# Splitting 125-partition transfers into 112 and 13, and a deeper ring of gathered expert rows

## The edit

Transfers between DRAM and 125 partitions of SBUF are issued in two parts, partitions 0 to 111 and 112 to 124, each adding 16 to the semaphore, so that every wait on them counts in 32. Bias rows are broadcast to 128 partitions and not 125. The ring of gathered expert rows has six slots in layer 0 (the two new ones lie in RB) and eight in layer 1, and its semaphores are kept for each layer.

```diff
+EVEN = 112
+BOTH = 32
+YRING = (6, 8)
...
+def spread(eng, dst, src, sem):
+
+    eng.dma_start(dst[0:EVEN], src[0:EVEN]).then_inc(sem, BOTH // 2)
+    eng.dma_start(dst[EVEN:R], src[EVEN:R]).then_inc(sem, BOTH // 2)
...
         def y_slot(layer, n):
 
+            s = n % YRING[layer]
             if layer == 1:
-                at = B3 + (n % 4) * D
+                at = B3 + s * D
+            elif s >= 4:
+                return rbf[0:R, (s - 4) * D:(s - 3) * D]
             elif n < 12:
-                at = B1 + (6 + n % 4) * D
+                at = B1 + (6 + s) * D
             else:
-                at = (PTO, PTO + D, B1 + 8 * D, B1 + 9 * D)[n % 4]
+                at = (PTO, PTO + D, B1 + 8 * D, B1 + 9 * D)[s]
             return F[0:R, at:at + D]
...
-                    sp.dma_start(WH[0:R, u.place % 2, 0:NT * AC].bitcast(F32).rearrange("p (j d) -> p j d", d=AC),
-                                 at_rows[:, :, c * AC:(c + 1) * AC]).then_inc(wc_full[u.place % 2], 16)
+                    spread(sp, WH[0:R, u.place % 2, 0:NT * AC].bitcast(F32).rearrange("p (j d) -> p j d", d=AC),
+                           at_rows[:, :, c * AC:(c + 1) * AC], wc_full[u.place % 2])
...
-                sp.dma_start(BI[0:R, n % 2, :], vec[q * QC:(q + 1) * QC].partition_broadcast(R))\
+                sp.dma_start(BI[:, n % 2, :], vec[q * QC:(q + 1) * QC].partition_broadcast(P))\
...
-                sp.dma_start(rows(B3)[:, 2 * g:2 * g + 2, :], x_v[:, 2 * g:2 * g + 2, :]).then_inc(x_in[g], 16)
+                spread(sp, rows(B3)[:, 2 * g:2 * g + 2, :], x_v[:, 2 * g:2 * g + 2, :], x_in[g])
...
-                sp.dma_start(out[i * R:(i + 1) * R, :], rows(B1)[:, i, :]).then_inc(out_stored, 16)
-            sp.wait_ge(out_stored, 16 * NT)
+                spread(sp, out[i * R:(i + 1) * R, :], rows(B1)[:, i, :], out_stored)
+            sp.wait_ge(out_stored, BOTH * NT)
...
-                    if n >= 4:
-                        pool.wait_ge(yg_used, 2 * NT * layer + n - 3)
+                    if n >= YRING[layer]:
+                        pool.wait_ge(yg_used, 2 * NT * layer + n - YRING[layer] + 1)
...
-                act.dma_start(two(RB[0:R, m % 4, :]), dpair(src, *divmod(m, NB))).then_inc(res_full[m % 4], 16)
+                spread(act, two(RB[0:R, m % 4, :]), dpair(src, *divmod(m, NB)), res_full[m % 4])
...
-                act.dma_start(x2_d[2 * g * R:2 * (g + 1) * R, :].rearrange("(t p) d -> p t d", p=R),
-                              rows(B3)[:, 2 * g:2 * g + 2, :]).then_inc(x2_stored, 16)
+                spread(act, x2_d[2 * g * R:2 * (g + 1) * R, :].rearrange("(t p) d -> p t d", p=R),
+                       rows(B3)[:, 2 * g:2 * g + 2, :], x2_stored)
```

More of the change, by code:

```diff
@@ L241, in build @@
         pbd = PT[:, :, 0:P]
-        gcn_b = F[0:R, PTO:PTO + D]
+        gcn_b = F[:, PTO:PTO + D]
         degs = F[:, PTO:PTO + T]
@@ L374, in build @@
         y_st = [sem(f"y_st{i}") for i in range(4)]
-        yg_full = [sem(f"yg_full{i}") for i in range(4)]
+        yg_full = [[sem(f"yg_full{layer}_{i}") for i in range(YRING[layer])] for layer in range(2)]
         yg_used = sem("yg_used")
@@ L409, in unit @@
                     count["counts"][at] += 1
-                    pe.wait_ge(wc_full[at], 16 * count["counts"][at])
+                    pe.wait_ge(wc_full[at], BOTH * count["counts"][at])
                 return u
@@ L1004, in _ @@
             sp.wait_ge(v_full, mark["deg"])
-            sp.dma_start(gcn_b, A["L0_gnn_b"].partition_broadcast(R)).then_inc(gcn_b_in, 16)
+            sp.dma_start(gcn_b, A["L0_gnn_b"].partition_broadcast(P)).then_inc(gcn_b_in, 16)
             counts()
@@ L1034, in _ @@
                     for g in range(NB):
-                        sp.wait_ge(xn_st[g], 16)
-                    sp.dma_start(rows(B1)[:, :, :], xn_d.rearrange("(i p) d -> p i d", p=R)).then_inc(xn_back, 16)
+                        sp.wait_ge(xn_st[g], BOTH)
+                    spread(sp, rows(B1), xn_d.rearrange("(i p) d -> p i d", p=R), xn_back)
             counts()
@@ L1093, in _ @@
             pool.wait_ge(zero_ready, 1)
-            pool.wait_ge(x_in[NB - 1], 16)
+            pool.wait_ge(x_in[NB - 1], BOTH)
             table = at_d.rearrange("(p c) o -> p (c o)", p=P)
@@ L1137, in _ @@
                 for g in range(NB):
-                    pool.wait_ge(xn_rt[g], 16 * 2 * (1 + layer))
+                    pool.wait_ge(xn_rt[g], BOTH * 2 * (1 + layer))
                 def gather(b):
@@ L1169, in _ @@
                     i, k = divmod(n, 2)
-                    if n >= 4:
-                        pool.wait_ge(yg_used, 2 * NT * layer + n - 3)
+                    if n >= YRING[layer]:
+                        pool.wait_ge(yg_used, 2 * NT * layer + n - YRING[layer] + 1)
                     pool.indirect_dma_start(out=y_slot(layer, n), out_offset=None, in_=y_d[layer],
                                             in_offset=bass.IndirectOffsetOnAxis(ap=gidx[0:R, k, i:i + 1], axis=0))\
-                        .then_inc(yg_full[n % 4], 16)
+                        .then_inc(yg_full[layer][n % YRING[layer]], 16)
         @block.scalar
@@ L1229, in store_xn @@
                 act.wait_ge(xn_ready, base + 2 * g + 2)
-                act.dma_start(xn_d[2 * g * R:2 * (g + 1) * R, :].rearrange("(t p) d -> p t d", p=R),
-                              src[:, 2 * g:2 * g + 2, :]).then_inc(xn_st[g], 16)
+                spread(act, xn_d[2 * g * R:2 * (g + 1) * R, :].rearrange("(t p) d -> p t d", p=R),
+                       src[:, 2 * g:2 * g + 2, :], xn_st[g])
             def piece_at(j, lag):
@@ L1246, in store_piece @@
                     act.wait_ge(res_used, NQ * NB * n_res[0] + m + 1)
-                    act.dma_start(dpair(store[0], *divmod(m, NB)), pair(B3, *divmod(m, NB))).then_inc(store[1], 16)
+                    spread(act, dpair(store[0], *divmod(m, NB)), pair(B3, *divmod(m, NB)), store[1])
                 def extra(j):
@@ L1296, in store_normed @@
                     act.wait_ge(xn_ready, (1 + 2 * layer) * NT + i + 1)
-                    act.dma_start(xn_d[i * R:(i + 1) * R, :], xn_tile(layer, i)).then_inc(xn_rt[b], 16)
+                    spread(act, xn_d[i * R:(i + 1) * R, :], xn_tile(layer, i), xn_rt[b])
             def routed_pair(layer, b):
@@ L1510, in _ @@
             act.dma_start(degs, deg_d[0, :].partition_broadcast(P)).then_inc(dinv_in, 16)
-            act.wait_ge(x2_stored, 16 * NB)
+            act.wait_ge(x2_stored, BOTH * NB)
             linear_residual(B1, x2_d, store=(xm_d, xm_stored))
@@ L1516, in store_own @@
                 act.wait_ge(v_free, mark["ws0"] + m + 1)
-                act.dma_start(dpair(hs_d, *divmod(m, NB)), two(RB[0:R, m % 4, :])).then_inc(hs_st[m % 4], 16)
+                spread(act, dpair(hs_d, *divmod(m, NB)), two(RB[0:R, m % 4, :]), hs_st[m % 4])
             def own_part(j):
@@ L1526, in _ @@
             store_own(last)
-            act.wait_ge(xn_back, 16)
+            act.wait_ge(xn_back, BOTH)
             act.wait_ge(xl_done, mark["xl_ws0"])
@@ L1533, in _ @@
             for q in range(4):
-                act.wait_ge(hs_st[q], 16 * NQ * NB // 4)
+                act.wait_ge(hs_st[q], BOTH * NQ * NB // 4)
             linear_residual(B3, hs_d)
-            act.wait_ge(xm_stored, 16 * NQ * NB)
+            act.wait_ge(xm_stored, BOTH * NQ * NB)
             linear_residual(B2, xm_d, lead=turned_pair, store=(xs_d, xs_stored))
@@ L1542, in _ @@
             act.wait_ge(v_free, mark["agg2"])
-            act.wait_ge(xs_stored, 16 * NQ * NB)
+            act.wait_ge(xs_stored, BOTH * NQ * NB)
             def norm_1(j):
@@ L1650, in ln_routed @@
                     ve.wait_ge(s_full, rt_s[layer, b - back])
-                    ve.wait_ge(xn_rt[b - back], 16 * 2 * (layer + 1))
+                    ve.wait_ge(xn_rt[b - back], BOTH * 2 * (layer + 1))
                 ln_group(b, row((B3, B1)[layer]), lambda i: xn_tile(layer, i))
@@ L1656, in scores @@
                 for b in range(NB - XN_TILES[layer] // 2, NB):
-                    ve.wait_ge(xn_rt[b], 16 * 2 * (layer + 1))
+                    ve.wait_ge(xn_rt[b], BOTH * 2 * (layer + 1))
                 d(ve.tensor_copy(small["lg"], PA[0:R, 0, 0:NT * E]))
@@ L1671, in evac @@
                         ve.wait_ge(v_free, v.n)
-                        ve.wait_ge(res_full[m % 4], 16 * (n // 4 + 1))
+                        ve.wait_ge(res_full[m % 4], BOTH * (n // 4 + 1))
                         ve.tensor_tensor(o, o, piece, ALU.add).then_inc(res_used, 1)
                     else:
-                        ve.wait_ge(res_full[m % 4], 16 * (n // 4 + 1))
+                        ve.wait_ge(res_full[m % 4], BOTH * (n // 4 + 1))
                         emptied(ve.tensor_tensor(o, bank2(), piece, ALU.add))
@@ L1812, in combine @@
                     i, k = divmod(n, 2)
-                    ve.wait_ge(yg_full[n % 4], 16 * (5 * layer + n // 4 + 1))
```

(15 more changed lines are left out.)

## The program it belongs to

```python
xn = layernorm(x)
x = x + L0_gnn(xn, edges, ...) + L0_mix(xn, ...)        # graph convolution; linear attention, 16 heads
x = x + L0_ffn(layernorm(x), ...)                       # 8 experts, top 2, capacity 391
xn = layernorm(x)
x = x + L1_gnn(xn, edges, ...) + L1_mix(xn, ...)        # two SAGE layers; linear attention
x = x + L1_ffn(layernorm(x), ...)                       # 8 experts, top 2
return x

def L0_gnn(x, edge_index, W, b):
    # edges and self loops, symmetric norm 1/sqrt(deg[src] * deg[dst])
    msg = (x @ W)[src] * norm[:, None]
    return relu(segment_sum(msg, dst) + b)
```

## Where the time went without the edit

| what | value |
|---|---|
| time, median of 3 runs | 3582.38 us |
| the profiled execution's own time (span) | 3585.0 us |
| TensorE matmul busy | 3130.7 us, 87% |
| VectorE busy | 2093.7 us, 58% |
| ScalarE busy | 1289.4 us, 36% |
| GpSimd busy | 401.6 us, 11% |
| chain that ended last: TensorE / VectorE / DMA / issue | 53% / 4% / 3% / 2% |
| load of 1,024 KB over 128 partitions (gate weights), issue to landing | 5.5 us |
| gather of expert rows, issue to landing, median | 9.4 us |
| DMA rate in the last of 40 slices (89.6 us each) | 177 GB/s, DMA engines 50% busy |

### Its profile

How to read it: one execution, slowest core, us unless ns; L and a number is a source line. 1 busy time by engine, 2 the same in 40 slices (tenths; PEclk the granted TensorE clock), 3 DMA queues, 4 the chain that set the end, 5 groups by cost and what they waited for, 6 DMA issues and landing times.

```text
span 3585.0 us, 52301 instructions
## 1 busy us (share of the span) xinstructions
PE 3130.7 (87%) x21816; PEld 2858.4 (80%) x21816; DVE 2093.7 (58%) x3678; ACT 1289.4 (36%) x2211; POOL 401.6 (11%) x302
## 2 busy tenths in 40 slices
PE   4999999989969879999569999988998999969990
PEld 4998797579958478898469998888998999968980
DVE  4986377977637734444556655665364734646662
ACT  2453055544411023333234424433144413335550
POOL 0034443432000010000200000000000000011002
PEclk8999999999979889999789999999999999969995
DMA  5422124122023054644541100332221322148875
GB/s 204 135 53 39 1 39 109 1 48 73 15 94 120 12 147 157 190 145 148 174 148 50 36 26 26 110 127 80 84 82 54 105 77 84 66 156 262 266 230 177
DMA packets 283230, 371.98 MB, mean 104 GB/s; under 512 B 45544, under 2 KB 233752, under 8 KB 281192
## 3 DMA queue, kind: packets, MB, share of 16 engines
q1 hardware_dynamic: 169816, 209.50, 18.6%
q0 software_dynamic: 51248, 68.03, 8.0%
q10 hardware_dynamic: 61904, 90.67, 7.2%
HBM read 291.72 MB, written 83.74 MB: 105 GB/s over the span
## 4 chain that ended last, share of the span: by engine, by line
PE 53%; DVE 4%; DMA 3%; issue 2%; ACT 1%; ACTq 1%; POOL 0%; another core or an unknown queue 0%; POOLq 0%; DVEq 0%; SPq 0%
PE PV L430 12%; PE PV L431 11%; PE PV L432 11%; PE PV L534 5%; PE PS L430 3%; PE PS L432 3%; PE PS L431 3%; DMA b<-y_d,gidx 2%; PE PA L565 1%; PE PA L458 1%; ACTq L1490 1%; DVE b L1816 1%; PE PA L850 0%; PE PV L841 0%; PE PV L862 0%
## 5 line engine op out<-in xcount | busy, mean ns | idle before, releaser
L430 PE MATMUL PV<-WH,b_split 128*125 128x256 f32 (+2 forms) x3708 | 1093.9, 295 | 155.7 <-DVE b_split L1602 138.0
L431 PE MATMUL PV<-WH,b_split 128*125 128x256 f32 (+2 forms) x3708 | 1081.4, 292 | 0.0
L432 PE MATMUL PV<-WH,b_split 128*125 128x256 f32 (+2 forms) x3708 | 1079.9, 291 | 0.0
L1602 DVE TENSOR_TENSOR b_split<-b,b_split 128x500 fp32r<-128x500 f32 x1040 | 688.1, 677 | 469.3 <-ACT b_split L1207 454.9
L1207 ACT CAST b_split<-b 128x500 fp32r<-128x500 f32 x1040 | 625.2, 612 | 819.5 <-PE PV L432 723.2
L430 PEld LDWEIGHTS PV<-WH,b_split 128*125 128x125 f32 (+2 forms) x3708 | 707.4, 191 | 181.4 <-issue 122.0
L431 PEld LDWEIGHTS PV<-WH,b_split 128*125 128x125 f32 (+2 forms) x3708 | 709.9, 191 | 10.1
L432 PEld LDWEIGHTS PV<-WH,b_split 128*125 128x125 f32 (+2 forms) x3708 | 706.6, 191 | 11.4
L1585 DVE TENSOR_TENSOR WH<-WS,WH 128x1024 fp32r<-128x1024 f32 x292 | 344.5, 1221 | 154.3 <-ACT WH L1192 153.0
L1192 ACT CAST WH<-WS 128x1024 fp32r<-128x1024 f32 x292 | 291.9, 1050 | 192.2 <-DMA WS<-in_L_gnn_W_neigh 149.0
L430 PE MATMUL PV<-b_split,WH 128*128 128x250 f32 (+3 forms) x1136 | 336.6, 296 | 8.5 <-DVE b_split L1602 6.4
(11 more groups left out here) (260 smaller groups left out, 3806.5 us busy)
## 6 DMA issues: line engine op xcount, KB each, us to landing
WS<-in_L_ffn_w SPq DMA_DIRECT2D x46, 1024.0 KB, 6.9
WH<-at_d SPq DMA_DIRECT2D x20, 1220.7 KB
WS<-in_L_ffn_gate_w SPq DMA_DIRECT2D x16, 1024.0 KB, 5.5
WS<-in_L_ffn_up_w SPq DMA_DIRECT2D x16, 1024.0 KB, 6.0
WS<-in_L_ffn_down_w SPq DMA_DIRECT2D x16, 1024.0 KB, 5.1
y_d<-b ACTq DMA_DIRECT2D x60, 256.0 KB
y_d<-b ACTq DMA_DIRECT2D x64, 196.0 KB
b<-key_d POOLq DMA_DIRECT2D x4, 2560.0 KB, 9.7
```

Of the source, the lines that this page charges most:

```text
L430: pe.matmul(o, a[0], b[0], start=start, stop=False, **kw)
L431: pe.matmul(o, a[0], b[1], start=False, stop=False, **kw)
L432: return pe.matmul(o, a[1], b[0], start=False, stop=stop, **kw)
L1602: ve.tensor_tensor(lo, src, hi.bitcast(F32), ALU.subtract).then_inc(xl_done, 1)
```

## On the chip

New time over old: 0.976, so faster.

The change makes the kernel faster: 3494.58 us (median of four, 3490.64 to 3499.49) against 3581.36 us, ratio 0.976, 95% interval 0.9746 to 0.9773. That is 87 us; the two profiled executions, at 3585.0 and 3488.8 us, lie 96 us apart.

What follows compares the result with a forecast made beforehand. It took TensorE, busy 87% of the span, to hide smaller transfers in the long linear stages, with gains only elsewhere: 18 + 14 + 5 + 12 + 3 = 52 us, so 3582 becomes 3530 us, range 3490 to 3572.

Steps and rivals of the forecast that it cites:

- Start: At the kernel's start VectorE waits 17.1 us for x; at the 128-partition pace 5 us would be won.
- TensorE's clock: TensorE's own work over the whole kernel: the prediction names no clock effect and counts no gain for it.
- Degree pass: TensorE waits 22.1 us for four of the count loads; at the 128-partition pace 14 us would be won.
- First expert sum and x2 stores: Layer 0: x2 stores give back 12 of 18 us, six slots for gathered rows 3.
- The 12 us for the stores: Two 1,000 KB stores of x2 hold ScalarE's queue for 18 us; 12 of these would come back.
- the 3 us for the six slots: In layer 0's expert sum, where VectorE's own work sets the pace, six slots would win 3 us.
- the pace of a 128-partition load: Yardstick for loads and stores: a 1,024 KB load over 128 partitions has landed after 5.5 us.
- Last stretch: From 3500 us on, gathers wait for slots and compete with ten output stores; 18 of 26 us would be won.
- The danger that was named: ScalarE's queue: some 190 second issues add 72 us; a third exposed, rows already well spread, gives 3606 us; slower: 0.07.

## Looking back

### Why the prediction held, and where its sum did not

The forecast was 3530 us, 52 us faster, within 3490 to 3572; measured were 3494.58 us, 87 us faster. The direction and the mechanism were right, the size was not: the time lies at the lower edge of the range, and in a second measurement of the same kernel, 3489.58 us, just below it. The sum fell short in terms that were too small or missing, so that the range held is in part luck.

**The main cause is the row count of the transfers.** A transfer of 125 rows moved about 110 GB/s (two stores of 1,000 KB held ScalarE's queue for 8.71 and 9.55 us), and 112 + 13 rows removed that limit. With the split alone, four slots as before, the kernel took 3497.36 us, 82 us less than its 3579.73 us before on the same chip. With parts of 115 and 10 rows, the same number of transfers and nearly the same sizes, it took 3603.54 us, slower than unsplit. With 64 and 61 rows it took 4538.51 us. So neither the shorter transfer nor the second one in flight helps; what counts is how the rows divide among the DMA engines. The mean busy share of the 16 engines, while the 5,000 KB of normed rows were reloaded, shows it: 0.33 at 131 GB/s for 125 rows (five of 16 are 0.31), 0.32 for 115 and 10, 1.00 at 270 GB/s for 112 and 13, and 0.06 at 26 GB/s, one of 16, while parts of 61 rows drained. The Trainium skill ("DMA: Bandwidth & Descriptors", "Why a DMA increments its semaphore by 16 and not by 1") says that the number of engines is the largest up to 16 that divides the rows, which gives 5 for 125 and for 115, 16 for 112 and 1 for 61; the shares above agree.

**Start: 5 us forecast, 21.2 measured.** This term was the worst sized. It was taken from VectorE's 17.1 us of waits for x, and of these 9.7 us went. But the edge lists stood behind x in SyncE's queue, and VectorE waited another 10.2 us for one of them before and not at all after. The two make 19.9 of the 21.2 us by which the first attention sum starts earlier.

**A stretch that was left out: 15.7 us.** The sum held nothing for the time between the first expert sum's end and the first counts of layer 1. There a reload of 5,000 KB in 125 rows stood in SyncE's queue, and the weight load issued behind it was held for 34.10 us; after the change it was held for 2.15. ScalarE waited 8.1 us for these weights, and one of its own stores stood for 6.0 us; both are gone after. TensorE's waits for operand pieces in this stretch fell from 31.0 to 17.0 us, and it reached the counts 15.7 us sooner. The list of waits shows only these late effects; the queue's own timeline shows where they start.

**TensorE's clock, a term at nothing.** The same 21816 products took 3130.7 us before and 3111.2 after, 19.5 us less. In the neighbour sum no wait shrank, since TensorE has none in its products there, and yet they took 108.4 us instead of 111.9 at a mean granted clock of 0.97 instead of 0.94, and the work behind them 24.9 instead of 29.0 us at 0.70 instead of 0.59; that covers the 6.7 us won there, which the sum also lacked. The four traces with 112 + 13 rows show 3099.5 to 3111.2 us for the whole run; those of the kernel before, of the deeper ring alone and of 115 + 10 rows show 3130.7 to 3132.9. That the shorter waits raise the clock is suggested by this and not shown; before the change it also fell to 0.68 from 1140 to 1150 us, where TensorE had been busy without a wait since 1050 us.

**Degree pass (TensorE sums the counts as they load): 14 us forecast, 18.6 measured.** TensorE's pass over the five count loads went from 53.7 to 35.1 us. Its waits for counts fell from 22.1 to 9.2 us, which is 12.9, near the forecast; the other 5.7 us are its own work, 32.0 and then 26.3 us at a mean granted clock of 0.75 and then 0.86.

**First expert sum and x2 stores: 15 us forecast (12 + 3), 8.9 measured.** The 12 us for the stores were right: from the first store to ScalarE's next weight cast it took 27.0 us before and 15.4 after. But the 3 us for the six slots did not come. From the first gather to the first store it took 92.6 us before, 93.5 with the deeper ring alone, 95.6 with the split and four slots, and 96.7 with both; why the split makes this part longer was not isolated. How the pace of a 128-partition load gives 12 us, or 14 for the counts, is not worked out in the forecast: two stores at 5.5 us each would still take 11 of the 18 us that they took.

**Last stretch: 18 us forecast, 25.9 measured.** From the first gather to the end it went from 85.0 to 59.2 us. The forecast took the pace of the first four gathers, 2.2 us apart, as the limit, 52 us to VectorE's last sum instead of 78, and let the stores eat 8 of these 26 us. In fact the last sum ended 55.6 us after the first gather instead of 78.5, and the tail behind it shrank from 6.5 to 3.5 us. DMA rose from 179 GB/s at 58% busy to about 260 GB/s at 91%. The deeper ring needs the split for its part: alone it won 4.6 us there, with the split 9 to 14.

**The danger that was named did not come.** Some 190 transfers on ScalarE's queue became two issues, about 0.31 + 0.45 us where one took 0.26; the forecast reckoned up to 72 us, and by these times it is 95. With the even split no linear stretch got clearly longer (the worst, 984.0 us before, lost 2.2 in one trace and won 8.8 in another), and TensorE's waits for cast pieces in the linear layers fell from 138.0 to 104.8 us. ScalarE itself waits for TensorE there (720.9 us after, 723.2 before), which leaves room for the issues. With 115 + 10 rows, where the spread is as poor as before and the second issue is paid, the kernel did become 24 us slower; how much of that the issues cost was not measured.

What stays open is how much the ring adds to the split in the whole time: 3 and 6.5 us between medians, within the intervals.

### What to carry to other kernels

Look at the row count of a transfer before its size: if no large number up to 16 divides it, split off the odd rows so that the main part divides by 16, and check the split, since 115 + 10 gave nothing and 64 + 61 cost 959 us. Read the timelines of the issuing queues beside the list of waits: an issue that took 10 to 30 us instead of 0.4 stood behind transfers that had not drained, and everything behind it in that queue was late. The DMA busy share in that stretch tells the two reasons apart: a third busy was a badly spread transfer, fully busy was too many bytes. A deeper ring of gathered rows was worth 9 to 14 us in the last stretch once the stores were spread, and 4.6 us without that.

### What was not expected of the hardware

A slow transfer holds the queue that issues it, and also issues of other transfers behind it: 34.10 us for a weight load behind 5,000 KB in 125 rows, 119.15 us when 61 of the 125 rows were one part. And TensorE's own work changed with a change of transfers alone: 3130.7 us for its products before, 3111.2 with 112 + 13 rows and 3261.7 with 64 + 61 rows, at mean granted clocks of 0.929, 0.941 and 0.850.
